# Layer 7's expert outputs turned, with their products in float32r parts

**Profiler page.** How to read it: one execution, slowest core, us unless ns; L and a number is a source line. 1 busy time by engine, 2 the same in 40 slices (tenths; PEclk the granted TensorE clock), 3 DMA queues, 4 the chain that set the end, 5 groups by cost and what they waited for, 6 DMA issues and landing times.

```text
span 1398.3 us, 24369 instructions
## 1 busy us (share of the span) xinstructions
PE 1277.0 (91%) x9050; PEld 1133.7 (81%) x9050; DVE 786.9 (56%) x2139; ACT 705.8 (50%) x1490; POOL 205.5 (15%) x196
## 2 busy tenths in 40 slices
PE   5898899999998988999987988999999988899998
PEld 4697689999996766879955967999999877587898
DVE  6675555666327647653357836556743366486522
ACT  5663465656533364445447535556463335545443
POOL 1054100002232002000012620000203220110000
PEclk9999999999999999999999999999999989999999
DMA  7000000004573000000000000000228430000000
GB/s 279 1 1 1 1 1 1 2 1 165 174 256 130 24 1 5 1 1 16 1 16 1 1 1 0 2 1 1 101 80 282 150 136 1 1 1 1 1 8 9
DMA packets 30530, 64.94 MB, mean 46 GB/s; under 512 B 3374, under 2 KB 19024, under 8 KB 29648
## 3 DMA queue, kind: packets, MB, share of 16 engines
q1 hardware_dynamic: 15728, 49.56, 10.0%
q10 hardware_dynamic: 12640, 9.62, 2.1%
q0 software_dynamic: 2048, 4.20, 0.9%
HBM read 54.33 MB, written 9.04 MB: 45 GB/s over the span
## 4 chain that ended last, share of the span: by engine, by line
PE 67%; DVE 15%; ACT 7%; issue 4%; POOL 3%; DMA 3%; SPq 0%; DVEq 0%; ACTq 0%; POOLq 0%
PE psum L795 58%; PE psum L842 9%; ACT probs L1214 2%; DVE xn L1587 2%; DVE probs L1731 2%; DMA arenaA<-rows_dram 1%; DVE query_parts L1829 1%; ACT arenaB L1214 1%; POOL rs L1461 1%; POOL rows_dram L1499 1%; POOL arenaA L1507 1%; ACT query_parts L1214 1%; DVE arenaC L1639 1%; ACT arenaA L1214 1%; DMA rows_dram<-xn,row_at 1%
## 5 line engine op out<-in xcount | busy, mean ns | idle before, releaser
L1214 ACT ACTIVATE arenaB<-psum 128x512 f32<-128x512 f32 x448 | 168.2, 427 | 105.9 <-PE psum L842 104.9
L1214 ACT ACTIVATE arenaA<-psum,vec 128x512 f32<-128x512 f32 (+1 forms) x208 | 125.4, 615 | 153.1 <-PE psum L795 152.6
L795 PE MATMUL psum<-arenaD,arenaB 128*128 128x128 f32 (+2 forms) x1440 | 186.8, 279 | 7.4 <-ACT arenaB L1214 7.4
L795 PE MATMUL psum<-moe,arenaA 128*128 128x128 f32 x1504 | 187.2, 279 | 3.3 <-DVE gt L1760 1.6
L795 PEld LDWEIGHTS psum<-arenaD,arenaB 128*128 128x128 f32 (+1 forms) x1440 | 177.6, 196 | 12.8 <-ACT arenaB L1214 11.8
L795 PEld LDWEIGHTS psum<-moe,arenaA 128*128 128x128 f32 x1504 | 180.7, 196 | 8.4 <-issue 3.8
L1214 ACT ACTIVATE probs<-probs,nmax 128x589 f32<-128x589 f32 x128 | 100.9, 789 | 152.8 <-DVEq L1734 152.6
L842 PE MATMUL psum<-w_first,probs 128*128 128x128 f32 (+2 forms) x1120 | 161.2, 275 | 9.3 <-ACT arenaB L1214 6.9
L1461 POOL TENSOR_TENSOR rs<-ve,half_power 128x4 f32<-128x4 f32 x36 | 37.4, 1039 | 787.4 <-DVE ve L1569 783.6
L842 PEld LDWEIGHTS psum<-w_first,probs 128*128 128x128 f32 (+2 forms) x1120 | 131.9, 144 | 16.6 <-DVE probs L1742 5.6
L1731 DVE CUSTOM_DVE_ANT_0 probs<-psum,shift 128x589 f32<-128x589 f32 x128 | 98.6, 771 | 82.4 <-PE psum L795 80.1
(11 more groups left out here) (224 smaller groups left out, 2041.8 us busy)
## 6 DMA issues: line engine op xcount, KB each, us to landing
moe<-in_w_moe_dram SPq DMA_DIRECT2D x60, 512.0 KB, 5.4
moe<-in_w_moe_dram SPq DMA_DIRECT2D x2, 4096.0 KB, 12.5
moe<-in_w_folds_dram SPq DMA_DIRECT2D x3, 1024.0 KB, 10.6
outs_dram<-arenaC ACTq DMA_DIRECT2D x8, 384.0 KB, 5.6
rows_dram<-arenaB SPq DMA_DIRECT2D x2, 960.0 KB, 12.8
arenaA<-rows_dram SPq DMA_DIRECT2D x2, 768.0 KB, 5.7
arenaA<-rows_dram ACTq DMA_DIRECT2D x2, 768.0 KB, 10.4
w_l<-in_w_l_dram ACTq DMA_DIRECT2D x1, 1500.0 KB, 15.9
```

What stands on the lines that cost most here:

```text
L795: return nc.tensor.matmul(out, lhsT, rhs, start=start, stop=stop, skip_group_check=shared)
L1214: return nc.scalar.activation(out, in_, func, **kw)
```

**Timings so far.**

| what | value |
|---|---|
| median of three runs | 1406.57 us |
| profiled execution, its own time | 1400.12 us |
| its span | 1398.3 us |
| TensorE matmul busy | 1277.0 us (91%) |
| VectorE busy | 786.9 us (56%) |
| ScalarE busy | 705.8 us (50%) |
| GpSimd busy | 205.5 us (15%) |
| TensorE's share of the chain that ended last | 67% |

**Task.**

```python
def _L3_ffn_ref(x, Wr, br, W1, b1, W2, b2):
    probs = jax.nn.softmax(x @ Wr + br, axis=-1)
    ...                                   # keep: experts up to TOP_P of the probability
    gate = probs * keep
    h = jax.nn.relu(jnp.einsum('bth,ehf->betf', x, W1) + b1[None, :, None, :])   # F = 512
    y = jnp.einsum('betf,efh->beth', h, W2) + b2[None, :, None, :]
    return jnp.einsum('bte,beth->bth', gate, y)
...
x = x + jnp.tanh(g_ffn[1]) * _L1_ffn_ref(_layernorm(x), ...)      # layer 3: two experts a row
...
x = x + jnp.tanh(g_ffn[3]) * _L3_ffn_ref(_layernorm(x), ...)      # layer 7
```

**Modification.** The outputs of an expert are computed with the 128 output features on the partitions and the 512 rows as columns, from float32r parts of weights and of inner values, three products for each block. ScalarE writes the high part of the inner values, VectorE the full values and the rest of the fourth block, GpSimd the rests of the first three. The gates are turned, stored to HBM and read back, one expert's row spread over all partitions; VectorE multiplies with them, GpSimd adds up in `summed`, and TensorE turns the sum at the end of a sample. The parts of the inner values have one buffer. `combine` is cut into four steps, each with its own statistics, and the gathers come in their order.

```diff
     def moe(l, s, between={}):
+        if s == 0:
+            do("split_tokens", l, 0)
+            do("turn_gates", 0, gen())
+            do("spread_gates", 0)
         for e in range(E + 1):
...
             if e < E and (s or e > 1):
                 hidden(l, s, e)
+            if e < E:
+                do("split_hidden", s, e)
+                do("split_outputs", s, e)
             for step in between.get(e, ()):
                 step()
-            if e in (2, 3) and l == 7:
-                do(("turn_gates", "gate_bias")[e - 2], s, gen())
+            if s == 0 and e == 6:
+                do("turn_gates", 1, gen())
+                do("spread_gates", 1)
+            if e == 1:
+                do("gate_bias", s, gen())
             if e:
                 do("expert_out", l, s, e - 1, gen())
+        do("turn_sum", s, gen())
...
-               28: (lambda: do("combine", 0), lambda: norm_stats(4, 0)), 29: (lambda: norm_apply(4, 0),),
+               25: (lambda: do("combine", 0, 0),), 26: (lambda: do("combine", 0, 1),), 27: (lambda: do("combine", 0, 2),),
+               28: (lambda: do("combine", 0, 3), lambda: norm_stats(4, 0)), 29: (lambda: norm_apply(4, 0),),
...
-    small_attention(4, {0: (lambda: do("rows_back", 1),), 6: (lambda: do("combine", 1), lambda: norm_stats(4, 1)),
-                        7: (lambda: norm_apply(4, 1),),
+    small_attention(4, {0: (lambda: do("rows_back", 1),), 4: (lambda: do("combine", 1, 0),), 5: (lambda: do("combine", 1, 1),),
+                        6: (lambda: do("combine", 1, 2),), 7: (lambda: do("combine", 1, 3), lambda: norm_stats(4, 1)),
...
+        hidden_all = sb("hidden_parts", [128, 2, FT, 640], mybir.dt.float32r)
+        hidden_parts = [hidden_all[:, n, :, 0:L] for n in range(2)]
...
+        def output_read(eng, s, e, f):
+            if f < FT - 1:
+                eng.wait_ge(*part_read.at(s, e, f))
+            else:
+                eng.wait_ge(*tensor_did("out", 7, s, e))
...
# SyncE
+                    sp.wait_ge(*reader_did("gT", s))
+                    sp.dma_start(dram[f"gates{s}"], gT).then_inc(gates_stored[s].sem, 16)
+                    sp.wait_ge(gates_stored[s].sem, it[0] * 16 + 16)
+                    for e in range(E):
...
+                        sp.dma_start(gate_cols[n % 4], dram[f"gates{s}"][e:e + 1, :].broadcast_to([128, L])).then_inc(gates_in[n % 4].sem, 16)
...
# TensorE
             def expert_out(l, s, e, i):
-                out_of(l, s, e, i, "pj")
+                pe.wait_ge(*outputs_low.at(s, e))
+                for f in range(FT):
+                    pe.wait_ge(*(hidden_low.at(s, e, f) if f < FT - 1 else hidden_last.at(s, e)))
+                    if f == 0:
+                        take(i)
+                    wh, wl = [a[:, 128 * f:128 * f + 128] for a in output_parts[e % 2]]
+                    hh, hl = [a[:, f, :] for a in hidden_parts]
+                    mm(slot(i, L), wh, hh, start=f == 0, stop=False)
+                    mm(slot(i, L), wl, hh, start=False, stop=False)
+                    last = mm(slot(i, L), wh, hl, start=False, stop=f == FT - 1)
+                    if f < FT - 1:
+                        last.then_inc(*part_read.mark(s, e, f))
+                last.then_inc(*filled[i].mark("out", l, s, e))
+
+            def turn_sum(s, i):
+                pe.wait_ge(*summed_ready.at(s, E - 1))
+                take(i)
+                for t in range(NT):
+                    last = tr(slot(i, 128, at=128 * t), summed[s][:, 128 * t:128 * t + 128], 128)
+                last.then_inc(*filled[i].mark("sum", s))
...
# ScalarE
             def hidden(l, s, e, fi, i):
                 act.wait_ge(*filled[i].at("hid", l, s, e, fi))
+                if in_parts(l, s, e):
+                    output_read(act, *expert_before(s, e), fi)
+                    f(hidden_parts[0][:, fi, :], slot(i, L), ACT.Relu, bias=V("b1_3", 4 * e + fi)).then_inc(*hidden_high.mark(s, e, fi))
+                    return
...
+            def split_hidden(s, e):
+                if in_parts(7, s, e):
+                    return
+                for fi in range(FT):
+                    if e:
+                        output_read(act, s, e - 1, fi)
+                    f(hidden_parts[0][:, fi, :], tokens_of[e % 2][:, fi, :], ACT.Copy).then_inc(*hidden_high.mark(s, e, fi))
+
+            def split_outputs(s, e):
+                if E * s + e >= 2:
+                    n = E * s + e - 2
+                    act.wait_ge(*tensor_did("out", 7, n // E, n % E))
+                f(output_parts[e % 2][0], W["pj"][:, 512 * e:512 * e + 512], ACT.Copy).then_inc(*outputs_high.mark(s, e))
...
# GpSimd
+            def split_hidden(s, e):
+                for fi in range(FT - 1):
+                    if (s, e) != (0, 0):
+                        output_read(pool, *expert_before(s, e), fi)
+                    pool.wait_ge(*hidden_high.at(s, e, fi))
+                    if in_parts(7, s, e):
+                        pool.wait_ge(*reader_did("hid", 7, s, e, fi))
+                    nc.gpsimd.tensor_tensor(hidden_parts[1][:, fi, :], tokens_of[e % 2][:, fi, :], hidden_parts[0][:, fi, :].bitcast(F32), ALU.subtract)\
+                        .then_inc(*hidden_low.mark(s, e, fi))
+
+            def expert_out(l, s, e, i):
...
+                nc.gpsimd.tensor_tensor(summed[s], gated[(E * s + e) % 2], summed[s], ALU.add).then_inc(*summed_ready.mark(s, e))
...
# VectorE
+            def hidden(l, s, e, fi, i):
+                if not in_parts(l, s, e):
+                    return
+                dve.wait_ge(*hidden_high.at(s, e, fi))
+                v.tensor_scalar(tokens_of[e % 2][:, fi, :], slot(i, L), V("b1_3", 4 * e + fi), 0.0, ALU.add, ALU.max)\
+                    .then_inc(*free[i].mark("hid", l, s, e, fi))
+
+            def split_hidden(s, e):
+                fi = FT - 1
...
+                v.tensor_tensor(hidden_parts[1][:, fi, :], tokens_of[e % 2][:, fi, :], hidden_parts[0][:, fi, :].bitcast(F32), ALU.subtract)\
+                    .then_inc(*hidden_last.mark(s, e))
+
+            def split_outputs(s, e):
+                dve.wait_ge(*outputs_high.at(s, e))
+                high, low = output_parts[e % 2]
+                v.tensor_tensor(low, W["pj"][:, 512 * e:512 * e + 512], high.bitcast(F32), ALU.subtract).then_inc(*outputs_low.mark(s, e))
+
             def expert_out(l, s, e, i):
                 dve.wait_ge(*filled[i].at("out", l, s, e))
-                for t in range(NT):
-                    last = v.scalar_tensor_tensor(x[:, s, t, :], slot(i, 128, at=128 * t),
-                                                  gt[:, s, 7, E * t + e:E * t + e + 1], x[:, s, t, :],
-                                                  ALU.mult, ALU.add)
...
+                v.tensor_tensor(gated[n % 2], slot(i, L), gate_cols[n % 4], ALU.mult).then_inc(*free[i].mark("out", l, s, e))
+
+            def turn_sum(s, i):
...
+                v.tensor_tensor(xs, slot(i, L), xs, ALU.add).then_inc(*free[i].mark("sum", s))
...
-            def combine(s):
-                dve.wait_ge(gathered[s].sem, it[0] * 128 + 128)
-                for n in range(2 * NT):
...
+            def combine(s, t):
+                dve.wait_ge(gathered[s][t].sem, it[0] * 32 + 32)
+                for n in (t, NT + t):
+                    link(v.scalar_tensor_tensor(x[:, s, t, :], back[s][:, 128 * n:128 * n + 128], plc[:, s, 48 + n:49 + n],
+                                                x[:, s, t, :], ALU.mult, ALU.add))
+                v.bn_stats(stat[:, s, t, :], x[:, s, t, :]).then_inc(*stats_ready.mark(4, s, t))
```

More of the change, by code:

```diff
@@ L361, in moe @@
     def moe(l, s, between={}):
+        if s == 0:
+            do("split_tokens", l, 0)
+            do("turn_gates", 0, gen())
+            do("spread_gates", 0)
         for e in range(E + 1):
-            if s == 0 and e == 0:
-                do("split_tokens", l, 0)
             if e + 1 < E and in_parts(l, s, e + 1):
@@ L411, in schedule @@
                         19: (lambda: cycle(0, 2), lambda: do("global_net", 0, 2, gen())),
-                        20: (lambda: do("global_net", 0, 3, None), lambda: cycle(0, 3))})
+                        20: (lambda: do("global_net", 0, 3, None), lambda: cycle(0, 3))},
+                    {7: (lambda: norm_apply(4, 1),)})
     late = 7
@@ L522, in program @@
         arenaB = sb("arenaB", [128, 5 * L])
-        arenaD = sb("arenaD", [128, 5120])
+        with nc.sbuf_tensor("arenaD", [128, 5120], F32) as arenaD:
+            pass
+        hidden_all = sb("hidden_parts", [128, 2, FT, 640], mybir.dt.float32r)
+        hidden_parts = [hidden_all[:, n, :, 0:L] for n in range(2)]
         probs = sb("probs", [128, 4464])
@@ L562, in program @@
         cmp = probs[:, 3696:3696 + 3 * NT * E * E].rearrange("p (n c) -> p n c", n=3)
-        gT = arenaD[0:E, 4096:4096 + L]
+        gT = arenaB[0:E, 2048:2048 + L]
         v1 = [a[:, :].rearrange("p (c n) -> p c n", c=5) for a in (arenaA, arenaD)]
@@ L570, in program @@
```

(100 more changed lines are left out.)

**Estimate beforehand.** The prediction took TensorE to set the pace in layer 7. Per pair, about minus 8, plus 12 and minus 3 us came to near nothing, so it forecast 1406 us, range 1388 to 1426.

**After the run.** New time over old: 1.0581, so slower.

The changed kernel takes 1483.91 us (median of four runs, 1483.04 to 1491.39) against 1403.6 us of the kernel before in the same runs: ratio 1.0581, interval 1.0538 to 1.0624. It is slower by 80 us, far outside the range of 1388 to 1426. The profiled execution took 1491.39 us.

The account below looks back on a forecast made before the run.

Parts of the forecast that it names:

- The saving per expert: Layer 7, TensorE: outputs in parts priced at 2.98 us instead of 3.81, taking 0.83 us from TensorE per expert.
- 8 us per pair: Layer 7: estimated gain from a period of 6.2 us instead of 6.8, over 14 experts of a pair.
- The period of 6.2 us: Layer 7's loop of experts: estimated time per expert with one buffer for inner values, instead of 6.8 us.
- all fit under 5.96 us: Layer 7, per expert: VectorE's eight passes 5.5 us, GpSimd 5.3 us, ScalarE near 4 us, all within 5.96 us.
- The loop itself: Layer 7, last read to next expert's first product: one ScalarE and three VectorE passes, about 3 us, covered by inner products.
- The prediction's rival: Layer 7: GpSimd and VectorE slow each other or hand over late; period 6.9 us or more, 1430 us; slower 0.33.
- The losses at the seams: Layer 7, 12 us per pair: first expert's splits 4, second sample's gates 3, turning each sum 2 to 3 twice.
- The combining of rows: Layer 3: six of eight additions and three statistics run before the last gather, worth 2 to 4 us per pair.

**Why the prediction was wrong.**

**The main cause.** The kernel became slower by 80 us because the float32r parts of an expert's outputs put VectorE passes with two SBUF operands on the loop that ties one expert to the next (the parts of the inner values have one buffer), and GpSimd's subtractions hold exactly these passes up. With the outputs turned as in the change but computed plain, the kernel took 1404.33 us against 1405.86 before it, so all of the loss hangs on the parts. With GpSimd's three subtractions per expert cut to one column, so that the rests of three of four blocks are left out, and all other passes and products kept, it took 1438.85 us instead of 1483.91: 45 of the 80 us. VectorE's rest and its split of the output weights fell from means of 1.12 and 1.35 us to 0.69, the steady period of an expert from 7.53 us to about 6.1, and most output products came back to the full clock.

**What holds VectorE up.** It is GpSimd's reading. With GpSimd filling 1024 columns in place of each subtraction, 91.5 us of work that reads nothing, the two passes took 0.693 and 0.685 us and the kernel 1432.18 us. With copies, which read one operand, single passes rose to 1.02 and 1.10 us. VectorE's passes with one operand in PSUM did not stretch beside the subtractions: the full inner values took 0.75 us (0.754 at most) in the changed kernel, and the product with the gate 0.68 where it ran in the middle of them, with the split of the output weights moved ahead of the inner values. The Trainium skill, "SBUF — State Buffer", section "Who interferes with whom", says that "A DVE instruction with two SBUF inputs contends with a GpSimd instruction that reads SBUF, not with one that only writes it" (DVE is VectorE), and its section "Summary: rules for kernel authors" that the second of the two to issue then blocks until the first finishes; the trace agrees, with a pass of 0.69 us that took 1.75 beside subtractions, ending 0.55 us after the last of them (1447.21 against 1446.66), and 0.685 beside fills.

**The saving per expert: mis-sized.** The prediction took 0.83 us from TensorE per expert, the difference of two durations, and a period of 6.8 us before. Records of neighbouring products overlap; the period read from start to start was 6.32 us, and the two kinds of output products took 3.49 and 2.86 us to the start of what follows, a difference of 0.63. Even the 6.1 us of a quiet GpSimd gives 0.2 us per expert, so "8 us per pair" was never there.

**The period of 6.2 us: the step that failed most.** All eight VectorE passes were priced at 0.69 us, and GpSimd's work was set beside them as if it ran free: "all fit under 5.96 us". The loop itself was drawn rightly (one ScalarE pass and VectorE passes between the last read and the next product), and with GpSimd's subtractions cut to one column the period was 6.1 us; but in the kernel GpSimd subtracts just in that stretch, and the period was 7.53. The prediction's rival had the mechanism, GpSimd and VectorE slowing each other, with a period of 6.9 us or more and 1430 us: its time was too low, and so was its chance, a part of the 0.33 for slower. Putting the split of the output weights ahead of the inner values did not escape it: that pass took 1.78 us beside GpSimd's addition, the period stayed at 7.35, and the kernel took 1456.99 us.

**The losses at the seams: right in kind, too small.** Start, turn of the sums and the gates were priced at 12 us per pair. Between starts in the second pair, the way to the first outputs grew by 7.0 us, the seam between the samples by 7.2 and the tail by 4.6, 19 us in all, and the first sample, where VectorE also ranks the gates, by 16.7. The steady second sample grew by 10.3.

**The clock: left out.** After waits of 1.7 to 4.5 us some of TensorE's products ran at the lower of its two levels, 1.2 GHz instead of 2.4: twelve of them took 4.56 us at a granted 0.62 against 3.02 at 1.00, and seven groups of 16 in the second pair took 4.56 to 5.36 us. That cost about 13 us there, where the kernel before lost 1.7 in one group, so it is some 11 of the 46 us by which the second pair's layer 7 grew. With GpSimd's subtractions cut to one column two such groups remained, about 3 us. All seven stand behind such a wait, so the clock adds to what the waits cost; but a wait alone does not bring it on, as those of 1.71 to 1.75 us in the steady loop were followed by products at the full clock.

**The combining of rows: the gain came, at another place.** The prediction expected 2 to 4 us per pair from adding the gathered rows as they arrive, ahead of the last gather. The statistics behind them came no earlier. GpSimd's timeline in the kernel before, second pair, from the first gather of the second sample to the root that follows the statistics:

```profile
1117.14 1.01 POOL L1507 DMA_INDIRECT arenaA<-outs_dram,row_at  x1 [12.17 <-DMA outs_dram<-arenaC]
...
1132.52 1.04 POOL L1461 TENSOR_TENSOR rs<-ve,half_power 128x4 f32<-128x4 f32 x1 [5.55 <-DVE ve L1569]
```

and in the changed kernel:

```profile
1168.09 1.02 POOL L1584 DMA_INDIRECT arenaA<-outs_dram,row_at  x1 [13.02 <-DMA outs_dram<-arenaC]
...
1184.01 1.05 POOL L1538 TENSOR_TENSOR rs<-ve,half_power 128x4 f32<-128x4 f32 x1 [6.09 <-DVE ve L1663]
```

It is 15.4 us before and 15.9 after. Six additions do run earlier, but the last two start at 1182.13 us, 5.2 us after the last gather was issued at 1176.96, behind the scores and the other steps of attention that the schedule puts before them. The gain lies in those steps. Before, VectorE did the eight additions and four statistics in one stretch (1128.48 to 1131.70 us), and TensorE waited for a step of the first sample's attention behind them. From that wait to TensorE's projection of the second sample:

```profile
1134.97 0.47 PE L842 MATMUL psum<-w_first,xn 128*128 128x128 f32 x1 [3.78 <-DVE xn L1667]
...
1147.08 1.99 PE L795 MATMUL psum<-seen,w_l 128*128 128x512 f32 x4 [0.69 <-ACT seen L1214]
```

and in the changed kernel:

```profile
1185.98 1.31 PE L849 MATMUL psum<-arenaD,arenaB 128*128 128x72 f32 x10 [1.42 <-DVE xn L1761]
...
1192.59 1.98 PE L849 MATMUL psum<-seen,w_l 128*128 128x512 f32 x4 [0.69 <-ACT seen L1273]
```

From the first gather to that projection it is 29.9 us before and 24.5 after; in the first pair it is 27.1 and 24.7. So 2.4 and 5.4 us were gained, about what the prediction expected, and not by earlier statistics.

**What stays open.** Some 35 us of the 80 remain with the subtractions cut. In the second pair's layer 7, 9.7 us of it lie in the first sample (52.2 us against 42.5 with plain outputs), where VectorE has the splits and the ranking of gates together, and 2.6 in the steady loop (43.3 against 40.7); no run took these apart, and the rest is not located. Nor is it shown why the profile of the changed kernel is 4.5 us behind at 148 us already (152.8 against 148.3 us at the same product), ahead of every step that the change touches; from 40 to 60 us its granted clock was 0.83 against 0.93. The five experiments' profiles are 4.4 to 5.5 us behind there too. This hides the first pair's gain from the combining.

**What to carry to other kernels.**

When work is spread over VectorE and GpSimd, do not price the two side by side: for every VectorE pass with two SBUF operands ask which GpSimd instruction reads SBUF at that moment, which of the two starts first, and whether that pass lies on the loop. One operand in PSUM keeps a pass out of it, as 0.68 to 0.75 us here, beside means of 1.12 and 1.35, showed. Take the period of a loop from start to start and not from the sum of durations, before a saving on it is priced.

**What was not expected of the hardware.**

A VectorE pass of 0.69 us took up to 1.75 us beside GpSimd's subtractions and GpSimd's own subtractions went from 1.26 to 1.72 us, as if each waited in turn for the other. Fills of 0.95 us beside the same passes cost them nothing (0.693 and 0.685 us).

Eight records of plain float32 products with 512 columns took 3.60 us, about as long as the 32 records with 128 columns (3.73 us). So turning the outputs costs TensorE nothing by itself, and the twelve records of the same outputs in parts took 3.02.
